# Cross-attention and mixture of experts on one core: which engine clips the experts' second halves

**Profile.** How to read it: one execution, slowest core, us unless ns; L and a number is a source line. 1 busy time by engine, 2 the same in 40 slices (tenths; PEclk the granted TensorE clock), 3 DMA queues, 4 the chain that set the end, 5 groups by cost and what they waited for, 6 DMA issues and landing times.

```text
span 116.6 us, 1512 instructions
## 1 busy us (share of the span) xinstructions
PE 106.9 (92%) x436; PEld 64.6 (55%) x436; DVE 91.4 (78%) x215; ACT 58.5 (50%) x107; POOL 35.5 (30%) x55
## 2 busy tenths in 40 slices
PE   5888789789997999979999999999999999999990
PEld 2363332526646485647756674656766766667540
DVE  0684849983899979626997998888998778878871
ACT  4147559881356716499679942441933323322400
POOL 1362999589996003992000000000400000000000
PEclk9999999999999999999999999999999999999999
DMA  3779950000000377533300003998436430000002
GB/s 85 257 223 336 341 188 0 6 3 0 0 3 11 110 289 273 226 95 76 90 20 0 3 11 126 235 274 254 106 113 203 131 92 0 0 0 0 0 0 90
DMA packets 8551, 12.44 MB, mean 107 GB/s; under 512 B 1072, under 2 KB 3904, under 8 KB 8544
## 3 DMA queue, kind: packets, MB, share of 16 engines
q1 hardware_dynamic: 8256, 12.05, 33.4%
q10 hardware_dynamic: 288, 0.32, 0.8%
HBM read 11.77 MB, written 0.59 MB: 106 GB/s over the span
## 4 chain that ended last, share of the span: by engine, by line
PE 63%; DVE 16%; issue 6%; ACT 5%; POOL 4%; DMA 3%; DVEq 0%; ACTq 0%; POOLq 0%
PE bank L1051 19%; PE bank L1011 10%; PE bank L1012 9%; PE bank L1015 9%; DMA x_sb<-in_x 3%; POOL r L355 3%; PE bank L887 2%; PE bank L1003 2%; PE bank L878 2%; ACT ge L773 2%; PE bank L991 1%; PE bank L908 1%; PE bank L926 1%; PE bank L899 1%; DVE bt L581 1%
## 5 line engine op out<-in xcount | busy, mean ns | idle before, releaser
L1011 PE MATMUL bank<-xh,w1h 128*128 128x512 f32 x64 | 35.2, 550 | 0.9 <-ACT ge L773 0.9
L773 ACT ACTIVATE ge<-bank,b_sb 128x512 f32<-128x512 f32 x32 | 21.5, 683 | 27.6 <-PE bank L1015 27.6
L1051 PE MATMUL bank<-sg,w_sb 128*128 128x512 f32 x62 | 31.4, 593 | 0.0
L1012 PE MATMUL bank<-xh,w1l 128*128 128x512 f32 x64 | 25.4, 397 | 0.0
L1015 PE MATMUL bank<-xlo,w1h 128*128 128x512 f32 x64 | 25.3, 395 | 0.0
L608 DVE SCALAR_TENSOR_TENSOR sg<-ge,pg 128x512 f32<-128x512 f32 x31 | 21.6, 697 | 2.0 <-ACT ge L773 1.8
L581 DVE TENSOR_SCALAR bt<-bank,b1p 128x512 f32<-128x512 f32 x25 | 18.7, 747 | 5.6 <-PE bank L1015 5.6
L1011 PEld LDWEIGHTS bank<-xh,w1h 128*128 128x128 f32 x64 | 12.1, 188 | 10.6 <-issue 3.5
L1012 PEld LDWEIGHTS bank<-xh,w1l 128*128 128x128 f32 x64 | 12.1, 189 | 6.6 <-issue 5.3
L598 DVE SCALAR_TENSOR_TENSOR pg<-bt,gates 128x512 f32<-128x512 f32 x23 | 15.7, 682 | 0.0
L1051 PEld LDWEIGHTS bank<-sg,w_sb 128*128 128x128 f32 x62 | 11.6, 188 | 4.3 <-issue 1.7
(11 more groups left out here) (110 smaller groups left out, 125.5 us busy)
## 6 DMA issues: line engine op xcount, KB each, us to landing
gates<-gate_rows SPq DMA_DIRECT2D x29, 256.0 KB, 3.7
w_sb<-in_w SPq DMA_DIRECT2D x4, 512.0 KB, 5.7
w_sb<-in_w SPq DMA_DIRECT2D x4, 256.0 KB, 6.0
x_sb<-in_x SPq DMA_DIRECT2D x2, 256.0 KB, 3.4
out<-o_sb SPq DMA_DIRECT2D x1, 256.0 KB, 3.5
out<-o_sb SPq DMA_DIRECT2D x2, 128.0 KB, 1.8
cx<-in_ctx ACTq DMA_DIRECT2D x1, 160.0 KB, 3.3
pk<-in_first ACTq DMA_DIRECT2D x1, 148.5 KB, 4.0
```

The lines of the kernel that those rows point to most:

```text
L773: nc.scalar.activation(ge[n % NS][:], HA[n % 2][:], ACT.Gelu_apprx_sigmoid, bias=b1_sb[:, n % E:n % E + 1]).then_inc(ge_made, 1)
L1011: nc.tensor.matmul(dst[:], high, xh[:, b], start=True, stop=False)
L1012: nc.tensor.matmul(dst[:], low, xh[:, b], start=False, stop=False)
L1051: nc.tensor.matmul(ACC[b][:], w2_sb[:, e], sg[n % NS][:], start=False, stop=last, skip_group_check=True).then_inc(down_done, 1)
```

**Starting point.**

| what | before |
|---|---|
| median of 3 runs | 118.85 us (118.71 to 118.86) |
| the profiled execution's own time | 118.4 us |
| span of that execution | 116.6 us |
| TensorE matmul busy | 106.9 us, 92% |
| VectorE busy | 91.4 us, 78% |
| ScalarE busy | 58.5 us, 50% |
| GpSimd busy | 35.5 us, 30% |
| chain of work that ended last | TensorE 63%, VectorE 16%, issue 6%, ScalarE 5%, GpSimd 4%, DMA 3% |

**Task.**

```python
LIMIT = 7.0; ALPHA = 1.702
x = x + xattn(layernorm(x), ctx, ...)          # first layer
# second layer, on xn, the normalised layernorm(x); gate_full (t, e) holds the softmax of the 4 best of 16 logits
h = einsum('th,ehd->etd', xn, w1) + b1[:, None, :]     # all 16 experts, 256 wide
a = minimum(h[..., ::2], LIMIT)
b = clip(h[..., 1::2], -LIMIT, LIMIT)                  # the clipped half
s = a * sigmoid(ALPHA * a) * (b + 1.0)
y = einsum('eti,eih->eth', s, w2) + b2[:, None, :]
out = x + einsum('eth,te->th', y, gate_full)
```

**Change tried.** The list of the steps whose clip is made on ScalarE becomes empty.

```diff
-ON_SCALAR = (2, 3, 4, 6, 7, 10, 11)
+ON_SCALAR = ()
 ON_VECTOR = tuple(n for n in range(STEPS) if n not in ON_SCALAR)
```

**Predicted.** TensorE was taken to bound the expert loop; clip 11 moves expert 13's first matmul by about 1.6 us, the first loss of about 0.7 included, so 118.85 + 1.6 = 120.45. Predicted 120.4 us, range 119.1 to 121.6.

**Outcome.** The kernel now needs 1.1% more time.

The changed kernel takes 120.03 us (median of 4 runs, 119.98 to 120.31) against 118.78 us before (118.66 to 118.86): a ratio of 1.0109, 95% interval 1.0097 to 1.0122, so 1.15 to 1.45 us slower. Its profiled execution took 120.31 us, with a span of 118.5 us.

A forecast was written before the change was run, and what follows sets the result against it.

The forecast's parts named there:

- TensorE sets the pace, VectorE has 0.3 us a step to spare, ScalarE's relief buys nothing: Expert loop, 40 to 70 us: TensorE bounds 2.27 us steps, VectorE has about 0.3 us spare, fourteen Relus leave non-binding ScalarE.
- Clip 11 at 66.05 to 66.8 us, and step 13's first matmul from 65.2 to 66.8: Expert 13's first matmul reuses clip 11's bank, so it must wait for that clip and moves by about 1.6 us.
- The terms from which the prediction worked back to 65.2: Matmul's old start, estimated back from the gelu released at 69.96: a 2.27 step, half a step of 1.4, 1.0 of transposes.
- VectorE is full: clips 7 to 11 push its queue back: VectorE after the early loss: clips of 0.66 us each delay its queue, putting clip 11 at 66.05 to 66.8 us.
- The early loss, 0.7 us: Clip 3 delays the second batch's statistics, normalisation and next gelu by 0.66 us; TensorE loses about 0.7 us near 50.39.
- The step that failed: In the early chain: GpSimd's inverse root and ScalarE's normalisation from 48.11 both come 0.66 us later, behind clip 3.
- The sum, 1.6 us forecast: Expert 13's first matmul moves about 1.6 us, first loss included, and later steps give nothing back: 118.85 + 1.6 = 120.45.
- The strongest way to the other side: Clips fall into VectorE's waits for ScalarE, TensorE's 0.64 us stall shrinks: 118.3 us; chances faster 0.08, within 0.2% 0.12.

**Why the prediction was right, and which term was off.**

The main cause of the 1.25 us is one wait: TensorE's first matmul of step 13 reuses the bank that step 11's clip reads, and with the change this clip is a VectorE pass that stands behind the second batch's gate choice in VectorE's queue. In the changed kernel that matmul idles 0.94 us for it, and step 13 runs 1.16 us later against the steps before it (its second matmul is 1.50 us late, step 7 was 0.34 us late). With step 11's clip alone moved to VectorE the kernel took 119.96 us against 118.81, a ratio of 1.0096, nearly the whole loss (1.0109). With the other six moved and step 11's left on ScalarE it took 118.88 against 118.81 (1.0007). With all seven moved, but step 11's clip and step 10's product queued ahead of the last part of the gate choice, it took 119.06 against 118.85 (1.0024), with the same VectorE work.

**TensorE sets the pace, VectorE has 0.3 us a step to spare, ScalarE's relief buys nothing: right.** A steady step is 2.26 us after and 2.27 before, and ScalarE, 8.5 us less busy, waits 27.7 instead of 24.5 us for TensorE from 45 us on. Later steps gave next to nothing back: 0.1 us of 1.5.

**Clip 11 at 66.05 to 66.8 us, and step 13's first matmul from 65.2 to 66.8: right in the wait, and near in the times.** Measured, with the input's later arrival of 0.52 us taken out, the clip started at 65.75 and the matmul at 66.64. The terms from which the prediction worked back to 65.2 (69.96 - 2.27 - 1.4 - 1.0) give 65.29.

**How clip 11 came to be there, "VectorE is full: clips 7 to 11 push its queue back": wrong in its weight.** The other six passes hardly push. With step 11's clip alone moved, it started 65.97 - 37.34 = 28.63 us after TensorE's second group of gate transposes (the common point from which traces are compared), where the product of step 10 had stood before (65.45 - 36.81 = 28.64); with all seven it was 66.27 - 37.33 = 28.94. The other six, 6 x 0.66 = 4.0 us of work, move it by 0.3, where the prediction's 66.05 is 0.6 later than 65.45. Most of the six went into time in which VectorE had waited before, 2.4 us for ScalarE's own Relus and 1.8 for a gelu (waits from 45 us on: us in total, times, longest):

```profile
DVE pg L594 <- ACT bt L785: 2.4, 3, 1.2
DVE sg L608 <- ACT ge L773: 1.8, 1, 1.8
```

The prediction gave no sum for 66.05, so that this time came out within 0.3 us is partly luck. What counts is that the new pass was queued behind the gate choice, while ScalarE had read the bank beside that work. The timeline of the kernel before already said it:

```profile
63.62 0.68 ACT L782 ACTIVATE bt<-bank,lmb 128x512 f32<-128x512 f32 x1
...
64.93 0.59 DVE L574 TENSOR_REDUCE gate<-og 128x64 f32<-128x256 f32 x1
65.45 0.68 DVE L608 SCALAR_TENSOR_TENSOR sg<-ge,pg 128x512 f32<-128x512 f32 x1
```

The first line is ScalarE's first Relu of step 11, which had read the bank by 64.30 us. The second is the end of the gate choice, the third the product of step 10, the pass ahead of which clip 11 is put. It started at 65.45 us, and step 13's matmul needed its bank at about 65.2.

**The early loss, 0.7 us: the right chain, and half its size.** The second batch's variance did come 0.66 us later, as the prediction had it from clip 3 ahead of it. ScalarE's normalisation, though, came only 0.35 us later, because GpSimd's chain between them got shorter: 48.98 - 46.47 = 2.51 us instead of 48.11 - 45.29 = 2.82 (two of its passes got shorter by 0.4 us each, and one longer by 0.6). The step that failed took GpSimd's times as fixed. The prediction also left out that TensorE waits 0.21 us for clip 4 at step 6. That adds nothing at step 7: with a gelu 0.35 us later and no other wait, TensorE would have waited 0.64 + 0.35 = 0.99 us there, and it waited 0.54. No run moved clip 3 alone, so this chain is read from the traces and not tested by itself. In timed runs the early loss is smaller still or not there: 0.08 us with the six other passes (-0.04 to 0.21) and 0.28 us with all seven and the two late passes put ahead of the last part of the gate choice (0.14 to 0.43), where one trace of each shows 0.31 and 0.35. Which is right within that is open.

**The sum, 1.6 us forecast and 1.25 measured: right in its main term.** The error in the early loss did not enter it, for the sum was the clip's end against the matmul's old start, and with a smaller early loss TensorE only comes sooner and waits longer for the same clip. Of the difference, 0.1 us is step 13 coming 1.50 us later and not 1.6, since the clip came earlier than forecast, 0.1 what the last 16 steps gave back (1.4 us at the end of the traces), and the rest lies between the traces and the timed runs.

**The strongest way to the other side**, the new passes all falling into VectorE's old waits and TensorE's stall of 0.64 us shrinking with them (118.3 us), came true in part: most of the time of six of the seven did fall into such waits, but the stall only went to 0.54 us with a wait of 0.21 in front of it, and nothing was gained: 118.88 us with those six alone.

**What to carry to other kernels.**

In this kernel, moving a pass to another engine cost by where it landed in that engine's queue, not by how much work was moved: one pass cost 1.15 us there and six others about 0.1. Look for who frees a buffer with it, and what long side work is queued in front. Read the start of the pass that it will be put ahead of, add the new pass, and compare the end with the time at which the consumer needs the buffer; that one comparison (65.45 + 0.75 = 66.2 against 65.2) gives most of this result. When a single reordering removes a wait, look at the next instruction in both queues before counting on the gain, since the wait may only move there.

**What the runs showed of the hardware.**

In these rows GpSimd's small passes, 128 x 4, last longer or shorter by which VectorE pass they start beside. Before, two of them started 0.1 us into VectorE's product pass, which reads two tiles of SBUF (`ge` and `pg`):

```profile
45.44 0.68 DVE L608 SCALAR_TENSOR_TENSOR sg<-ge,pg 128x512 f32<-128x512 f32 x1
45.54 1.48 POOL L355 TENSOR_TENSOR r<-v2b,half 128x4 f32<-128x4 f32 x1 [8.61 <-DVE v2b L511]
...
47.10 0.20 POOL L404 TENSOR_TENSOR mr<-mv,r 128x4 f32<-128x4 f32 x1
47.31 0.68 DVE L608 SCALAR_TENSOR_TENSOR sg<-ge,pg 128x512 f32<-128x512 f32 x1
47.39 0.68 POOL L406 TENSOR_SCALAR nmr<-mr 128x4 f32<-128x4 f32 x1
```

In the changed kernel both started beside a clip, which reads a bank of PSUM, and took 1.04 instead of 1.48 us and 0.23 instead of 0.68. The pass between them (L404) went the other way, from 0.20 beside a clip to 0.79 us beside passes with two tiles of SBUF:

```profile
46.62 0.75 DVE L581 TENSOR_SCALAR bt<-bank,b1p 128x512 f32<-128x512 f32 x1
46.72 1.04 POOL L355 TENSOR_TENSOR r<-v2b,half 128x4 f32<-128x4 f32 x1 [9.27 <-DVE v2b L511]
...
47.84 0.79 POOL L404 TENSOR_TENSOR mr<-mv,r 128x4 f32<-128x4 f32 x1
...
48.48 0.75 DVE L581 TENSOR_SCALAR bt<-bank,b1p 128x512 f32<-128x512 f32 x1
48.71 0.23 POOL L406 TENSOR_SCALAR nmr<-mr 128x4 f32<-128x4 f32 x1
48.91 3.03 POOL L349 TENSOR_TENSOR w1l<-w_sb,w1h 128x256 fp32r<-128x256 f32 x3
...
49.14 1.04 DVE L608 SCALAR_TENSOR_TENSOR sg<-ge,pg 128x512 f32<-128x512 f32 x1
50.11 1.22 DVE L598 SCALAR_TENSOR_TENSOR pg<-bt,gates 128x512 f32<-128x512 f32 x1
```

The last lines show the other direction: while GpSimd subtracts with two SBUF tiles, VectorE's passes with two SBUF inputs take 1.04 and 1.22 us instead of 0.68. That seems to have cost nothing here, since VectorE then waited 1.05 us for ScalarE anyway. The Trainium skill, page "SBUF — State Buffer", section "Who interferes with whom", says that a VectorE instruction with two SBUF inputs contends with a GpSimd instruction that reads SBUF, and that one with at most one SBUF input does not, outside certain faster modes; these rows agree (0.68 against 0.23 us for the same pass). No run here varied this alone, so it is read from the rows and not tested.

The time at which the first input lands varied by some 0.5 us (the first statistics, which wait for its DMA, started at 3.84 and 4.08 us in two executions of the kernel before and at 4.35 in one of the changed kernel), and the rest of the program moved with it. That is as much as some of the differences looked for here; counting from a common instruction took it out.
